# A pass over x moved from the counting part into the loop that computes ranks, and a zero fill moved the other way

**Profile.** One profiled execution on the slowest core, in us unless ns is written; L12 is line 12 of the kernel. 1 busy time (PEld: TensorE's weight loads), 2 busy tenths in 40 slices (PEclk: granted clock), 3 DMA queues, 4 the chain that ended last, 5 costly groups with the idle time before them and its releaser, 6 DMA issues. The chain is left out here.

```text
span 2997.0 us, 52727 instructions
## 1 busy us (share of the span) xinstructions
PE 2597.5 (87%) x13954; PEld 2178.3 (73%) x13954; DVE 2038.9 (68%) x5628; ACT 1349.7 (45%) x2777; POOL 1832.0 (61%) x2156
## 2 busy tenths in 40 slices
PE   1267763999989998699999996999999969999998
PEld 1134443788867777589999995888888858888886
DVE  6855546566556666378787776888888846666666
ACT  0045542444455555455555552433333335555553
POOL 4645553555467777577777765777777645555554
PEclk9999999999989999799999998999999989999999
DMA  9944004333344444333333323433333245455553
GB/s 275 322 160 159 12 4 153 99 105 116 102 128 137 142 153 155 122 115 114 111 119 111 114 93 101 137 119 114 114 114 112 88 122 156 148 155 152 155 153 113
DMA packets 147527, 387.63 MB, mean 129 GB/s; under 512 B 35384, under 2 KB 36344, under 8 KB 146843
## 3 DMA queue, kind: packets, MB, share of 16 engines
q0 software_dynamic: 101408, 304.38, 34.0%
q1 hardware_dynamic: 44970, 80.12, 7.8%
q10 hardware_dynamic: 1056, 2.10, 0.2%
HBM read 261.74 MB, written 149.28 MB: 137 GB/s over the span
## 5 line engine op out<-in xcount | busy, mean ns | idle before, releaser
L1472 PE MATMUL c_pu<-c_Zhi,parts 128*128 128x256 f32 x640 | 184.3, 288 | 10.2 <-DVE c_Zlo L1397 10.2
L1474 PE MATMUL c_pu<-c_Zhi,parts 128*128 128x256 f32 x640 | 183.7, 287 | 0.0
L1473 PE MATMUL c_pu<-c_Zlo,parts 128*128 128x256 f32 x640 | 182.5, 285 | 0.0
L800 POOL DMA_INDIRECT f_Gsrc<-rows,indexS x80 | 76.9, 961 | 169.5 <-PE f_phsrc L1968 164.2
L1910 DVE TENSOR_TENSOR f_Hlosrc<-f_phsrc,f_Hhisrc 128x512 fp32r<-128x512 f32 x80 | 55.3, 691 | 169.7 <-ACT f_Hhisrc L1880 131.4
L1886 ACT ACTIVATE f_Mhi<-f_pm 128x512 fp32r<-128x512 f32 x80 | 47.8, 598 | 265.9 <-DVE f_pm L1919 259.2
L804 POOL DMA_INDIRECT h<-a_rows,indexD x80 | 80.5, 1006 | 124.7 <-ACT a_rows L1058 118.0
L1634 ACT CAST d_Hhi<-d_ph 128x512 fp32r<-128x512 f32 x80 | 46.7, 584 | 227.9 <-PE d_ph L1748 223.4
L1364 ACT ACTIVATE c_pu<-c_pu,c_b1col 128x256 f32<-128x256 f32 x160 | 61.6, 448 | 168.9 <-PE c_pu L1474 168.9
L780 PE MATMUL a_po<-parts,a_Thi 128*128 128x512 f32 x320 | 132.9, 415 | 4.5 <-DVE a_Tlo L1090 4.2
L447 POOL DMA_INDIRECT edgesD<-r_cargoD,r_posiD x80 | 76.7, 959 | 93.9 <-DVE r_posiS L428 39.6
(11 more groups left out here) (433 smaller groups left out, 9898.2 us busy)
## 6 DMA issues: line engine op xcount, KB each, us to landing
rows<-n_xt SPq DMA_DIRECT2D x80, 260.0 KB
n_xt<-in_x SPq DMA_DIRECT2D x80, 256.0 KB
h<-q_zerorow SPq DMA_DIRECT2D x80, 256.0 KB
selrowsD<-selD SPq DMA_DIRECT2D x1, 2640.0 KB
selrowsS<-selS SPq DMA_DIRECT2D x1, 2640.0 KB
q_keyrowD<-in_dst POOLq DMA_DIRECT2D x1, 2560.0 KB
q_keyrowS<-in_src POOLq DMA_DIRECT2D x1, 2560.0 KB
o_wstage<-in_L_W ACTq DMA_DIRECT2D x2, 1024.0 KB
```

Source lines behind the costliest of these rows:

```text
L800: return pool.indirect_dma_start(out, None, table, bass.IndirectOffsetOnAxis(ap=rows, axis=0))
L1472: pe.matmul(psum_u[:, o, :], g.Whi[2][:, c, cols], Zhi[:, c, :], start=c == 0, stop=False)
L1473: pe.matmul(psum_u[:, o, :], g.Whi[2][:, c, cols], Zlo[:, c, :], start=False, stop=False)
L1474: ins = pe.matmul(psum_u[:, o, :], g.Wlo[2][:, c, cols], Zhi[:, c, :], start=False, stop=c == C - 1)
```

**Old kernel.**

| quantity | value |
|---|---|
| median of 3 runs | 2998.68 us (2993.54 to 3001.84) |
| profiled execution | 2999.4 us, span 2997.0 us |
| TensorE busy | 2597.5 us (87%) |
| VectorE busy | 2038.9 us (68%) |
| ScalarE busy | 1349.7 us (45%) |
| GpSimd busy | 1832.0 us (61%) |

**Task.**

```python
h = jnp.maximum(_layernorm(x, axis=-1), 0.0)      # x: 10000 x 512, float32
x = x + _L0_gnn_ref(h, edge_index, ...)           # h[src] summed by dst, twice
h = jnp.maximum(_layernorm(x, axis=-1), 0.0)
x = x + _L1_gnn_ref(h, ...)
h = jnp.maximum(_layernorm(x, axis=-1), 0.0)
x = x + _L2_gnn_ref(h, ...)
h = jnp.maximum(_layernorm(x, axis=-1), 0.0)
x = x + _L3_gnn_ref(h, edge_index_t, ...)
return x

def _layernorm(x, axis=-1, eps=1e-05):
    m = jnp.mean(x, axis=axis, keepdims=True)
    v = jnp.var(x, axis=axis, keepdims=True)
    return (x - m) / jnp.sqrt(v + eps)
```

**Change tried.** The first block loses the pass over x and gets the zero fill of h1. Its one-hot matrices are made for eight tiles at a time, by four VectorE instructions on broadcast operands, from bf16 copies of the keys; the one of D lies in memory that the weights take later. TensorE's counting loop is written out. In the second block the loop is unrolled over eight tiles instead of four and the scatters have eight buffers for each key. The pass over x runs in it: SyncE loads single tiles and stores four at once, VectorE takes statistics of each tile, ScalarE takes four tiles' square roots one step of four later, and VectorE refines them (one Newton step) and writes scales and biases straight into the rows, where GpSimd did this with a power function before. The core of the diff:

```diff
-        OHhi = {k: first.sb("ohhi" + k, [P, NT, NT], BF16) for k in KEYS}
+        OHhi = {"D": g.parts.bitcast(BF16)[:, 2 * N:2 * N + NT * NT].rearrange("p (t h) -> p t h", h=NT),
+                "S": first.sb("ohhiS", [P, NT, NT], BF16)}
...
+        s_zrow = sem("s_zrow")
+        q_zero = nc.alloc_semaphore("q_zero")
...
+                sp.wait_ge(s_zrow, 1)
+                with sp.Fori(0, NT) as t:
+                    sp.dma_start(g.h1[bass.ds(t * P, P), :], zero_row[:, 0:D]).then_inc(q_zero, 16)
...
+                    step(dve.tensor_copy(hi_b[k][:, :], hi_f[k][:, :]))
+                    step(dve.tensor_copy(lo_b[k][:, :], lo_f[k][:, :]))
...
-                def hot(T):
-                    one = bass.ds(T.t, 1)
+                with dve.Fori(0, NT // HOT) as group:
+                    some = bass.ds(group * HOT, HOT)
                     for k in KEYS:
-                        dve.tensor_scalar(OHhi[k][:, one, :], iota_b[:, 0:NT], hi_f[k][:, one], None, ALU.is_equal)
-                        dve.tensor_scalar(OHlo[k][:, one, :], iota_b[:, :], lo_f[k][:, one], None, ALU.is_equal)\
-                            .then_inc(s_one, 1)
-
...
-                pipeline(dve, GR, 0, 0, body)
+                        for out, part, width in ((OHhi[k], hi_b[k], NT), (OHlo[k], lo_b[k], P)):
+                            shape = [P, HOT, width]
+                            ins = dve.tensor_tensor(out[:, some, :],
+                                                    iota_b[:, 0:width].unsqueeze(1).broadcast_to(shape),
+                                                    part[:, some].unsqueeze(2).broadcast_to(shape), ALU.is_equal)
+                    ins.then_inc(s_one, 1)
                 for k in KEYS:
                     dve.wait_ge(s_rowload[k], 16)
                     step(dve.tensor_scalar(keyrow[k][:, NODES:N], keyrow[k][:, NODES:N], NODES, None, ALU.min))
...
+                for t in range(NT):
+                    if t % HOT == 0:
+                        pe.wait_ge(s_one, t // HOT + 1)
                     for k in KEYS:
...
+                        ins = pe.matmul(pcount[k][0:NT, 0:P], OHhi[k][:, t, :], OHlo[k][:, t, :],
+                                        start=t == 0, stop=t == NT - 1)
+                        if t == NT - 1:
+                            ins.then_inc(s_cnt, 1)
...
-        U = 4
+        U, R = 8, 8
...
+            posi = {k: f.ring("posi" + k, R, [P, 1], I32) for k in KEYS}
+            cargo = {k: f.ring("cargo" + k, R, [P, 4], F32) for k in KEYS}
...
+            q_moved = {k: f.sems("q_moved" + k, R) for k in KEYS}
...
+            QUAD = 4
+            QUADS = U // QUAD
+            xt = f.sb("xt", [P, U, EXT], F32)
+            ln = RootNorm(f, "ln", QUAD, 2)
+            q_x, q_ext = f.sems("q_x", U), f.sems("q_ext", QUADS)
+            f.semaphores.append(q_zero)
...
                 for rows, n in zip(g.xs, (1, P, P)):
                     sp.dma_start(rows[N + 1 - n:N + 1, :], zero_row[0:n, :]).then_inc(q_end, 16)
-                with sp.Fori(0, NT) as t:
-                    sp.dma_start(g.h1[bass.ds(t * P, P), :], zero_row[:, 0:D]).then_inc(q_end, 16)
-                sp.wait_ge(q_end, 16 * (7 + NT))
+                def quad(dram, T):
+                    return dram[bass.ds(T.t * P, QUAD * P), :].rearrange("(n p) d -> p n d", p=P)
+
+                def load(T):
+                    s, q = T.slot(U), T.slot(U) // QUAD
+                    wait(sp, q_ext[q], 16 * T.use(U))
+                    sp.sem_inc(q_tick, 1)
+                    sp.dma_start(xt[:, s, 0:D], io.x[bass.ds(T.t * P, P), :]).then_inc(q_x[s], 16)
+
+                def store(T):
+                    s, q = T.slot(U), T.slot(U) // QUAD
+                    sp.wait_ge(ln.s_bias, ln.number(T) + 1)
+                    sp.sem_inc(q_tick, 1)
+                    sp.dma_start(quad(g.xs[0], T), xt[:, s:s + QUAD, :]).then_inc(q_ext[q], 16)
+
+                def body(i):
+                    for u in range(0, U, QUAD):
+                        at(i, u + 1, -5, U, NT, store)
+                        for n in range(QUAD):
+                            at(i, u + 2, 2 + n, U, NT, load)
+
+                sp.wait_ge(q_const, 2 * R + 1)
+                pipeline(sp, GR, 1, 1, body)
+                for q in range(QUADS):
+                    sp.wait_ge(q_ext[q], 16 * GR)
+                sp.wait_ge(q_zero, 16 * NT)
+                sp.wait_ge(q_end, 16 * 7)
 
...
+                        wait(dve, q_moved[k][r], 16 * T.use(R))
...
+                def statistics_x(T):
+                    dve.wait_ge(q_x[T.slot(U)], 16 * (T.use(U) + 1))
+                    ln.statistics(dve, T, xt[:, T.slot(U), 0:D])
+
+                def aggregate_x(T):
+                    ln.aggregate(dve, q_tick, T)
+
+                def scale_x(T):
+                    some = slice(T.slot(U), T.slot(U) + QUAD)
+                    ln.scales(dve, T, xt[:, some, SCALE], xt[:, some, BIAS])
+
                 def body(i):
                     for u in range(U):
+                        if u % QUAD == 1:
+                            at(i, u, -QUAD - 1, U, NT, scale_x)
                         at(i, u, 1, U, NT, before)
                         at(i, u, 0, U, NT, pick)
-
-                pipeline(dve, GR, 1, 0, body)
+                        at(i, u, 0, U, NT, statistics_x)
+                        at(i, u, 0, U, NT, aggregate_x)
+
+                dve.wait_ge(q_const, 2 * R + 1)
+                pipeline(dve, GR, 1, 1, body)
 
             @block.gpsimd
...
-                    for s in range(U):
+                    for s in range(R):
                         pool.memset(cargo[k][s][:, 3:4], 0.0).then_inc(q_const, 1)
-                pool.wait_ge(q_const, 2 * U)
+                pool.memset(ln.eps[:, :], LN_EPS)
+                pool.memset(xt[:, :, BIAS + 1:EXT], 0.0).then_inc(q_const, 1)
...
                         nc.scalar.copy(cargo[k][r][:, 0:2], ends[:, bass.ds(T.t, 1), m:m + 2]).then_inc(q_ends[k], 1)
+
+                def root_x(T):
+                    ln.roots(nc, act, T)
 
                 def body(i):
...
                         at(i, u, 0, U, NT, table_of)
                         at(i, u, 1, U, NT, hot)
                         at(i, u, 0, U, NT, name_ends)
+                        if u % QUAD == 0:
+                            at(i, u, -QUAD, U, NT, root_x)
 
...
+                pipeline(act, GR, 1, 1, body)
 
             @block.tensor
...
+class RootNorm:
+
+
+    def __init__(self, e, name, group, sets):
+        self.group, self.sets = group, sets
+        self.stats = e.ring(name + "stats", 2, [P, 6], F32)
+        self.mean_var = e.ring(name + "mv", sets, [P, group, 2], F32)
+        self.eps = e.sb(name + "eps", [P, 1], F32)
+        self.root, self.guess, self.off = (e.ring(name + n, sets, [P, group], F32) for n in ("root", "guess", "off"))
+        self.s_stats, self.s_mean, self.s_root, self.s_step, self.s_bias = (
+            e.sem(name + n) for n in ("_stats", "_mean", "_root", "_step", "_bias"))
...
+    def statistics(self, dve, T, rows):
+        dve.bn_stats(self.stats[T.slot(2)][:, :], rows).then_inc(self.s_stats, 1)
+
+    def aggregate(self, dve, tick, T):
+        dve.wait_ge(self.s_stats, T.t + 1)
+        dve.sem_inc(tick, 1)
+        wait(dve, self.s_bias, self.number(T) - self.sets + 1)
+        dve.sem_inc(tick, 1)
+        dve.bn_aggr(self.mean_var[self.place(T)][:, T.j % self.group, :], self.stats[T.slot(2)][:, :])\
+            .then_inc(self.s_mean, 1)
+
+    def roots(self, nc, act, T):
+
+        h = self.place(T)
+        act.wait_ge(self.s_mean, T.t + self.group)
+        wait(act, self.s_bias, self.number(T) - self.sets + 1)
+        nc.scalar.activation(self.root[h][:, :], self.mean_var[h][:, :, 1], ACT.Sqrt, bias=self.eps[:, 0:1])\
+            .then_inc(self.s_root, 1)
+
+    def scales(self, dve, T, scales, biases):
+
+        h, number = self.place(T), self.number(T)
+        guess, off, mean, var = (self.guess[h][:, :], self.off[h][:, :], self.mean_var[h][:, :, 0],
+                                 self.mean_var[h][:, :, 1])
+        n = number * 5
+        dve.wait_ge(self.s_root, number + 1)
+        dve.reciprocal(guess, self.root[h][:, :]).then_inc(self.s_step, 1)
+        dve.wait_ge(self.s_step, n + 1)
+        dve.scalar_tensor_tensor(off, var, LN_EPS, guess, ALU.add, ALU.mult).then_inc(self.s_step, 1)
+        dve.wait_ge(self.s_step, n + 2)
+        dve.tensor_tensor(off, off, guess, ALU.mult).then_inc(self.s_step, 1)
+        dve.wait_ge(self.s_step, n + 3)
+        dve.tensor_scalar(off, off, -0.5, 1.5, ALU.mult, ALU.add).then_inc(self.s_step, 1)
+        dve.wait_ge(self.s_step, n + 4)
+        dve.tensor_tensor(scales, off, guess, ALU.mult).then_inc(self.s_step, 1)
+        dve.wait_ge(self.s_step, n + 5)
+        dve.scalar_tensor_tensor(biases, mean, -1.0, scales, ALU.mult, ALU.mult).then_inc(self.s_bias, 1)
```

(62 more changed lines are left out.)

**Forecast.** The prediction bounded the first block by the zero fill (82 us saved) and the second by x transfers beside the scatters (2 us added): 2998.7 - 82 + 2 = about 2919 us, range 2880 to 2962 us.

**Outcome.** Faster: a run takes 2.5% less time than it did.

The changed kernel took 2920.51 us (median of 4 runs, 2918.07 to 2921.05), the kernel before 2997.27 us (4 runs, 2993.54 to 3001.84). The ratio is 0.9748, 95% interval 0.9734 to 0.9763: 76.8 us, or 2.5%, faster. The profiled execution has a span of 2919.0 us.

What follows compares the result with a forecast made beforehand.

Steps and rivals of the forecast that it cites:

- The first block: First preparation block: it would end near 88 us instead of 170.6 us, set by the zero fill, saving 82 us.
- its two limits: Zero fill sets the first block, near 88 us; x transfers by DMA set the second, 276 us.
- the fills: First block: 80 zero fills of 262 KB at 0.81 us each, 65 us in all.
- the broadcasts: First block: two key broadcasts of 2.6 MB at 377 GB/s add some 14 us.
- The one-hot matrices for eight tiles at a time: First block, VectorE: an estimated 35 us, with chains of some 25 us, shorter than the zero fill.
- The rank loop's length: Second preparation block, 80 tiles: 276 us, 2 more than the 274 us before.
- The step that failed: Second block: the x pass needs 160 transfers' worth at 1.74 us, 278 us, just the present length.
- VectorE's stream: Second block: VectorE 2.75 us busy a tile, about 3.1 us with gaps between dependent instructions.
- The gain from eight buffers and fewer loop ends: Second block: eight buffers and half as many loop ends give back waits, paying for the rest; no size of its own.
- The way to a slower kernel: Second block: loads wait for stores, 21 us per four tiles, block 420 us, kernel 3063 us; chance of slower 0.07.

**Why the time came out as predicted, though one of its two limits was the wrong one.**

**The main cause.** The kernel became 76.8 us faster because the first preparation block, which had read and written 42 MB of x, shrank from 170.5 to 87.8 us, while the rank loop (the second block) took the same pass over x for only 6.6 us more (277.4 to 284.0 us). It could, because VectorE had stood idle there for some 1.5 us in each tile of 3.42 us: with the x pass outside and both scatters left out the loop took 190.2 us, with one scatter a tile 192.1 us, with both 277.7 us. The idle time belonged to the pair of scatters, and the x pass fills it: with the x pass inside, the loop takes 279.7 us without scatters and 282.1 us with them. Two limits, the scatters' at 3.42 us a tile and VectorE's new stream at 3.39 us, happen to have the same height. They are no plain maximum, though: with the statistics cut to 64 of 512 columns the loop took 244.6 us without scatters and 292.6 us with them, 15 us more than the scatters' limit in the kernel before.

**The first block: right, and for the reason given; its terms missed in both directions.** The forecast was an end at 88 us, set by 80 zero fills and two key broadcasts; it came at 87.8 us. In its last 27 us hardly anything but the fill ran, at 337 GB/s. With the fill put back into the rank loop the block ended at 61.9 us and the kernel took 2897.35 us. The forecast put the fills at 65 us and the broadcasts at 14 us, and had no term for the 9 us from their sum to 88 us. Two DMA queues of the changed kernel from 0 to 88 us (packets, MB, share of the 16 engines; q1 has the fills, q0 the broadcasts):

```profile
q1 hardware_dynamic: 11779, 21.03, 65.1%
q0 software_dynamic: 288, 5.24, 28.6%
```

Of the 88 us that is 57 us of the DMA engines' time for the fills and 25 us for the broadcasts. That the end came within 0.2 us of the forecast is luck.

The one-hot matrices for eight tiles at a time had been put at 35 us; their instructions add up to 40.8 us, and overlapping a little they ran from 9.74 to 47.2 us, hidden behind the fill. Two of their four rows in the changed kernel, and one of the four in the kernel before, where the others are 19.7, 19.1 and 18.3 us:

```profile
L254 DVE TENSOR_TENSOR selrowsD<-p_iotab,p_lobD 128x1024 bf16 x10 | 12.2, 1219 | 0.0
...
L254 DVE TENSOR_TENSOR parts<-p_iotab,p_hibD 128x640 bf16 x10 | 8.2, 819 | 0.0
```

```profile
L300 DVE TENSOR_SCALAR selrowsS<-p_iotab,p_lofS 128x128 bf16 (+1 forms) x80 | 19.8, 248 | 0.0
```

The kernel before spent 76.9 us on the same matrices. No run puts that form back alone; as an estimate from the two sums VectorE, through at 61 us here, would have been through at about 97 us and would have set the block's end in the fill's place.

In the changed kernel 1024 columns take 1219 ns and 640 take 819 ns: 384 columns in 400 ns, one in 1.04 ns. The Trainium skill, "VectorE: DVE Perf Modes", "What auto-detection actually checks", says that the engine takes its mode of twice the rate if every tensor is 16-bit with step 1 or -1. Here all are bf16, but the keys are broadcast along the columns, so their step is 0. The same page of the Trainium skill, section "The TRN2 errata — SBUF-src ops pay a fixed extra latency per instruction", has the rule (N+151)/0.96 ns for an fp32 tensor_tensor. Taken for the plain rate here, that is 1224 ns for 1024 columns and 824 ns for 640, an estimate from that page; the trace agrees to 5 ns in both.

**The rank loop's length: right in size (276 us forecast, 276.8 us from the first VectorE instruction to the end of the last scatter, as the forecast counted), wrong in its reason, so the match is luck.** The step that failed says that the x transfers set it, 160 transfers' worth at 1.74 us, because a fill had taken 1.74 us beside the scatters. That was the pace at which one loop's fills went in the kernel before, taken for the capacity of the DMA engines. There the fills were all issued 304.6 us into the kernel, and behind them, with the DMA engines 2% busy, a tile took 3.33 us, the same as beside them. With the fill added to the x pass 223 instead of 152 GB/s moved beside the same scatters, and the block grew from 284.0 to 289.4 us where that step would ask for 418. What stood in its place is VectorE's stream, which takes 279.7 us for the block with no scatter at all; the pair of scatters had held the loop without the x pass at 277.7 us.

**VectorE's stream: named, undersized.** The forecast had 2.75 us busy and about 3.1 us with gaps. Measured, it was busy 199.81 us for 70.5 tiles, 2.83 us each, and took 3.39 us with the gaps. So the gaps were the term that was too small, 0.56 us where the forecast had 0.35; 0.27 us of them is the wait between statistics and aggregation. The forecast's 1.65 us for what VectorE did before is too low as well: it divides VectorE's time by the tiles of TensorE's records, while VectorE's own 134 records, twelve a tile, are 11.2 tiles and 1.83 us each.

**The gain from eight buffers and fewer loop ends: small.** It was to pay for the rest and was given no size. In the kernel before, unrolling over eight tiles gave 2993.18 us with eight buffers and 2995.51 us with four, ratios of 0.9978 and 0.9982, and blocks of 274.0 and 276.9 us instead of 277.4. Together they give 3.4 us in the block there; in the changed kernel the longer tail (below) takes as much.

**The way to a slower kernel did not come.** It had a load of x wait so long for a store of four tiles that a round of four tiles takes 21 us. In the changed kernel one store was issued at 205.18 us and the next loads at 209.69 us:

```profile
205.18 0.22 SPq L348 DMA_DIRECT2D rows<-r_xt  x1
...
209.69 2.16 SPq L342 DMA_DIRECT2D r_xt<-in_x  x4
```

That is 4.5 us of a quad's 13.54 us, and the statistics never waited for their data. What the stores do seem to cost is the block's tail, as the last one is issued only at 365.1 us: 6.4 us from the end of the last scatter (365.4 us) to the next part (371.8 us), where it was 2.8 us. No run takes the tail apart.

**What stays open.** It is open why two scatters a tile hold the loop at 3.42 us and not at GpSimd's own 2.52 us. The traces show that the stalls come when GpSimd sends scatters without a pause, that ScalarE and VectorE stall at steps that wait for no scatter, and that four or eight buffers change the block by 3 us only. What joins the engines there was not isolated, nor why the block with the short statistics came out longer than that with the full ones.

**What to carry to other kernels.**

Work can be moved into a loop at almost no cost if the engine that must do it stands idle there, but ask first whose the idle time is, and size the engine's new stream with its small instructions and the waits between dependent ones. A rate read from one loop's transfers is that loop's pace, not the capacity of the DMA engines: look at the busy share beside it (0.44 here), and at what the loop does once the transfers are over. When the length agrees with one theory, take that limit away alone before believing it: here shrinking VectorE's work gained nothing, and only leaving out the scatters as well showed that both limits were real. And price each part of a change by itself: the x pass was moved to where there was room, but the zero fill was moved from a loop that hides it to a block whose end it sets, and put back into the loop it made the kernel 23 us faster, 2897.35 us.

**What the runs showed of the hardware that was not expected.**

- Two indirect scatters of 128 records a tile made a loop of 2.38 us a tile 87 us longer in 80 tiles, the scatter of key D alone 2 us. GpSimd itself needs 0.96 us for one and 0.30 us to the next; the rest of the price is paid by ScalarE and VectorE in stalls of up to 4 us.
- VectorE's stalls vanish when it is full. With statistics of 0.68 us in each tile VectorE has no gap over 0.7 us between 95 and 365 us in the changed kernel; with statistics of 0.22 us (64 of 512 columns) its idle time before a step of the pick is back, and in the one trace of each the block is longer, 292.6 us (87.46 to 380.02 us), than with the full work, 284.0 us.
- In one loop of fills, a zero fill of 262 KB took 0.81 us before the scatters began and 1.74 us beside them, with the DMA engines 44% busy; fills and x transfers from the same queue, beside the same scatters, together reached 223 GB/s at 76%. What slowed the fills was not their bytes.
- A statistics instruction takes 684 ns for 512 columns and 218 ns for 64, and the aggregation behind it starts 0.27 us after it ends.
